# One block for the tile loop and the last 32 recurrent steps of a graph attention and LSTM kernel

### Which function is being tuned?

```python
N, D = 8192, 256
h   = layernorm(x)                       # x: 8192 x 256, adj: 8192 x 8192, f32
Wh  = h @ W
e   = leaky_relu(Wh @ a1 + (Wh @ a2).T, 0.2); masked with -9e15 where adj == 0
x   = x + elu(softmax(e, axis=1) @ Wh)
xp  = layernorm(x) @ W_ih.T + b_ih + b_hh          # 8192 x 1024
for t in range(8192):                              # LSTM over the rows
    i, f, g, o = split(xp[t] + hs @ W_hh.T)
    c  = sigmoid(f) * c + sigmoid(i) * tanh(g)
    hs = sigmoid(o) * tanh(c)
g   = argmax(hs @ W_lin.T + b_lin)                 # 0 or 1 for each row
w   = g * hs; prefix = cumsum(w) - w; suffix = total - cumsum(w)
out = x + 2 * hs + prefix * fw_att + suffix * bw_att
```

### What does the change do?

The second block is dissolved. The steps of each engine are appended to that engine's stream in the first block, under new names where a name was taken (`load` is `load_back`, `logits` is `last_logits`, `body` is `last_step`, `pick` is `last_pick_of`), otherwise unaltered, and the definitions of semaphores, banks and slots move ahead of the block. In place of the barrier stand these waits (cut to its core, with the unaltered steps left out):

```diff
             @block.sync
+                sp.wait_ge(freed, QC * L)
+                sp.wait_ge(base_stored, 16 * OFF)
+                for s in range(BACK):
+                    bases(s)
+                with sp.Fori(0, WARM // BACK - 1) as i:
+                    for s in range(BACK):
+                        load_back(BACK * i + BACK + s, s)
+
+                sp.wait_ge(bases_back, 16 * WARM)
+                sp.wait_ge(x1_stored, 16 * L)
+                sp.wait_ge(in_stored, 16 * L)
             @block.gpsimd
+                pool.sem_inc(last_pick, 3)
...
-                pool.wait_ge(base_stored, 16 * OFF)
-                pool.wait_ge(x1_stored, 16 * L)
-                pool.wait_ge(in_stored, 16 * L)
+                pool.wait_ge(freed, QC * L)
+                nc.gpsimd.memset(strict, 1.0).then_inc(tables, 1)
+                nc.gpsimd.memset(ones, 1.0).then_inc(tables, 1)
...
             @block.scalar
+                act.wait_ge(in_stored, 16 * L)
...
+                steps(act, last_step)
             @block.vector
+                def last_step(r, s, first, final):
...
+                    if first:
+                        dve.wait_ge(base_ready, L - WARM + 1)
+                        hold(dve)
+                    for k in range(KD):
+                        half = slice(k * P, (k + 1) * P)
+                        dve.wait_ge(last_cell_tanh, 2 * r + (k + 1))
+                        v.scalar_tensor_tensor(out=h_slot[u][:, half], ...
...
+                dve.sem_inc(last_out, 1)
+                steps(dve, last_step)
+                output(WARM - 1, BACK - 1)
             @block.tensor
                 logits(L - 1, L - 1 - WARM)
...
-        with nc.Block() as block:
...
                 x_part(0, 0)
-                steps(pe, body)
+                steps(pe, last_step)
                 pe.wait_ge(last_hT, 2 * WARM)
-                logits(WARM - 1, 1)
+                last_logits(WARM - 1, 1)
```

More of the change, by code:

```diff
@@ L475, in quarter, with steps, loads @@
             return raw[:, u, :, c * W:(c + 1) * W]
+        x_part_mm, gates_mm, gates_tanh = sem("x_part_mm"), sem("gates_mm"), sem("gates_tanh")
+        last_cell, last_cell_tanh, last_h = sem("last_cell"), sem("last_cell_tanh"), sem("last_h")
+        last_hT_mm, last_hT, last_logit = sem("last_hT_mm"), sem("last_hT"), sem("last_logit")
+        last_pick, last_part, last_out = sem("last_pick"), sem("last_part"), sem("last_out")
+        bases_back, tables = sem("bases_back"), sem("tables")
+        parts = [(0, 2 * D), (2 * D, 3 * D), (3 * D, G4)]
+        banks = [[ps_g[0], ps_t[0], ps_o[0]], [ps_g[1], ps_t[0], ps_o[1]]]
+        turned_of = [ps_h, ps_t[1]]
+        h_slot = [flat[:, 1024:1024 + D], h2[:, :]]
+        hT_slot = [xnT, hT]
+        PER = OFF // WARM
+        assert PER * WARM == OFF and WARM % BACK == 0
+        def steps(eng, body):
+            body(0, 0, True, False)
+            with eng.Fori(0, WARM // BACK - 1) as i:
+                for s in range(BACK):
+                    body(BACK * i + 1 + s, (1 + s) % BACK, False, False)
+            for s in range(1, BACK):
+                body(WARM - BACK + s, s, False, s == BACK - 1)
+        def loads(r, s):
+            return 16 // BACK * r + (16 - 16 // BACK * s)
         with nc.Block() as block:
@@ L513, in _, with bases, load_back @@
                     sp.dma_start(x1_slot[s], x1_dram[:, OFF + s, :]).then_inc(x1_back[s], 16)
+                def bases(r):
+                    sp.dma_start(wh[:, bass.ds(r * PER, PER), 0:D], base_dram[:, bass.ds(r * PER, PER), :]).then_inc(bases_back, 16)
+                def load_back(r, s):
+                    sp.wait_ge(x_part_mm, r - (BACK - 1))
+                    sp.dma_start(xp_slot[s], xp_dram[:, bass.ds(r + OFF, 1), :].rearrange("k o g -> k (o g)")).then_inc(xp_back[s], 16)
+                    sp.wait_ge(last_out, r - (BACK - 2))
+                    sp.dma_start(x1_slot[s], x1_dram[:, bass.ds(r + OFF, 1), :].rearrange("k o d -> k (o d)")).then_inc(x1_back[s], 16)
+                    bases(r)
+                sp.wait_ge(freed, QC * L)
[3 more added lines that the diff above has]
+                with sp.Fori(0, WARM // BACK - 1) as i:
+                    for s in range(BACK):
+                        load_back(BACK * i + BACK + s, s)
+                sp.wait_ge(bases_back, 16 * WARM)
+                sp.wait_ge(x1_stored, 16 * L)
+                sp.wait_ge(in_stored, 16 * L)
             @block.gpsimd
@@ L616, in _ @@
                 store_base(L - 1 - WARM, OFF - 1)
-                pool.wait_ge(base_stored, 16 * OFF)
-                pool.wait_ge(x1_stored, 16 * L)
-                pool.wait_ge(in_stored, 16 * L)
+                pool.wait_ge(freed, QC * L)
+                nc.gpsimd.memset(strict, 1.0).then_inc(tables, 1)
+                nc.gpsimd.memset(ones, 1.0).then_inc(tables, 1)
+                pool.wait_ge(tables, 2)
+                nc.gpsimd.affine_select(out=strict, in_=strict, compare_op=ALU.is_gt, fill=0.0,
+                                        base=0, pattern=[[1, P]], channel_multiplier=-1).then_inc(tables, 1)
             @block.scalar
@@ L728, in _ @@
                 state_turned(L - 1)
+                act.wait_ge(in_stored, 16 * L)
+                def last_step(r, s, first, final):
+                    u = s % 2
+                    for j, (lo, hi) in enumerate(parts):
+                        act.wait_ge(gates_mm, 3 * r + (j + 1))
+                        nc.scalar.activation(xp[:, lo:hi], banks[u][j][:, 0:hi - lo], ACT.Tanh).then_inc(gates_tanh, 1)
+                    for k in range(KD):
+                        act.wait_ge(last_cell, 4 * r + (k + 3))
+                        nc.scalar.activation(w1[:, k * P:(k + 1) * P], c2[:, k * P:(k + 1) * P], ACT.Tanh,
+                                             scale=0.5).then_inc(last_cell_tanh, 1)
+                    for k in range(KD):
+                        act.wait_ge(last_hT_mm, 2 * r + (k + 1))
+                        nc.scalar.copy(hT_slot[u][:, k, :], turned_of[k][:, 0:P]).then_inc(last_hT, 1)
+                steps(act, last_step)
             @block.vector
@@ L925, in _, with last_pick_of @@
                 pick(L - 1 - WARM, 1)
+                def last_pick_of(r, u):
+                    dve.wait_ge(last_logit, r + 1)
+                    v.tensor_scalar(LD, ps_x[:, 0:1], BL[:, 0:1], None, ALU.add).then_inc(last_pick, 1)
+                    dve.wait_ge(last_pick, 3 * r + 4)
+                    v.tensor_scalar(LG, ps_x[:, 1:2], BL[:, 1:2], LD, ALU.add, ALU.is_gt).then_inc(last_pick, 1)
+                    dve.wait_ge(last_pick, 3 * r + 5)
+                    v.scalar_tensor_tensor(out=S2[:, 1 - u, :], in0=h_slot[u], scalar=LG, in1=S2[:, u, :],
+                                           op0=ALU.mult, op1=ALU.add).then_inc(last_pick, 1)
@@ new lines, in output @@
+                def output(r, s):
+                    u = s % 2
+                    base_of = wh[:, bass.ds(r + OFF, 1), 0:D].rearrange("k o d -> k (o d)")
+                    dve.wait_ge(x1_back[s], loads(r, s))
+                    v.tensor_tensor(base_of, x1_slot[s], h_slot[u], ALU.add).then_inc(last_part, 1)
+                    v.tensor_tensor(w3[:, :], S2[:, u, :], fb[:, 0, :], ALU.mult).then_inc(last_part, 1)
+                    dve.wait_ge(last_part, 4 * r + 2)
+                    v.tensor_tensor(base_of, base_of, w3[:, :], ALU.add).then_inc(last_part, 1)
+                    last_pick_of(r, u)
+                    dve.wait_ge(last_pick, 3 * r + 6)
+                    v.tensor_tensor(w2[:, :], S2[:, 1 - u, :], fb[:, 1, :], ALU.mult).then_inc(last_part, 1)
+                    dve.wait_ge(last_part, 4 * r + 4)
+                    v.tensor_tensor(base_of, base_of, w2[:, :], ALU.subtract).then_inc(last_out, 1)
@@ new lines, in last_step @@
+                def last_step(r, s, first, final):
+                    u = s % 2
+                    dve.wait_ge(gates_tanh, 3 * r + 1)
+                    v.scalar_tensor_tensor(out=w1b[:, :], in0=xp[:, D:2 * D], scalar=1.0, in1=c2[:, :],
+                                           op0=ALU.add, op1=ALU.mult).then_inc(last_cell, 1)
+                    dve.wait_ge(gates_tanh, 3 * r + 2)
+                    v.scalar_tensor_tensor(out=xn[:, :], in0=xp[:, 0:D], scalar=1.0, in1=xp[:, 2 * D:3 * D],
+                                           op0=ALU.add, op1=ALU.mult).then_inc(last_cell, 1)
+                    dve.wait_ge(last_cell, 4 * r + 2)
+                    for k in range(KD):
+                        half = slice(k * P, (k + 1) * P)
+                        v.scalar_tensor_tensor(out=c2[:, half], in0=w1b[:, half], scalar=0.5, in1=xn[:, half],
+                                               op0=ALU.mult, op1=ALU.add).then_inc(last_cell, 1)
+                    if first:
+                        dve.wait_ge(base_ready, L - WARM + 1)
+                        hold(dve)
+                    for k in range(KD):
```

(32 more changed lines are left out.)

### What did one profiled run look like?

How to read it: one execution, slowest core, us unless ns; L and a number is a source line. 1 busy time by engine, 2 the same in 40 slices (tenths; PEclk the granted TensorE clock), 3 DMA queues, 4 the chain that set the end, 5 groups by cost and what they waited for, 6 DMA issues and landing times. The chain is left out here.

```text
span 2731.9 us, 40450 instructions
## 1 busy us (share of the span) xinstructions
PE 2583.7 (95%) x10904; PEld 1992.2 (73%) x10904; DVE 2386.6 (87%) x3616; ACT 2099.2 (77%) x3171; POOL 312.6 (11%) x474
## 2 busy tenths in 40 slices
PE   4769999999999999999999999999999999996994
PEld 3557777777777777777777777777777777773662
DVE  4589999999999999999999999999999999973886
ACT  2478888888888888888888888888888888862331
POOL 3400000000000000000021111111111111121000
PEclk9989999999999999999999999999999999998996
DMA  9145555555565555555555556555555665521444
GB/s 255 42 95 144 135 137 137 137 137 137 140 146 138 146 146 146 146 139 134 133 134 134 148 142 150 144 134 133 134 135 145 147 150 141 132 87 52 138 129 148
DMA packets 106915, 370.58 MB, mean 136 GB/s; under 512 B 24448, under 2 KB 57728, under 8 KB 73984
## 3 DMA queue, kind: packets, MB, share of 16 engines
q1 hardware_dynamic: 91104, 320.09, 48.8%
q0 software_dynamic: 13824, 46.15, 4.4%
q10 hardware_dynamic: 1952, 3.94, 0.5%
HBM read 315.49 MB, written 54.59 MB: 135 GB/s over the span
## 5 line engine op out<-in xcount | busy, mean ns | idle before, releaser
L934 PE MATMUL ps_o<-wh,turnd 128*128 128x257 f32 x8192 | 1848.1, 381 | 16.1 <-DVE turnd L776 16.0
L934 PEld LDWEIGHTS ps_o<-wh,turnd 128*128 128x128 f32 x8192 | 1535.5, 190 | 288.8 <-issue 47.6
L637 ACT ACTIVATE ex<-raw,small 128x512 f32<-128x512 f32 x1024 | 679.1, 712 | 166.4 <-DVE small L762 166.4
L641 ACT ACTIVATE raw<-raw,small 128x512 f32<-128x512 f32 x1024 | 678.1, 711 | 0.0
L739 DVE CUSTOM_DVE_ANT_0 raw<-t_sb,raw 128x2048 f32<-128x2048 f32 x256 | 583.7, 2281 | 94.8 <-ACT raw L627 88.1
L769 DVE TENSOR_TENSOR raw<-ex,raw 128x1024 f32<-128x1024 f32 x512 | 612.6, 1211 | 33.7 <-ACT raw L641 30.2
L627 ACT ACTIVATE raw<-raw,small 128x2048 f32<-128x2048 f32 x256 | 504.9, 1997 | 174.7 <-DMA raw<-adj 161.5
L776 DVE STREAM_TRANSPOSE turnd<-raw 128x2048 f32<-128x2048 f32 x256 | 590.1, 2305 | 2.9 <-PE ps_o L934 0.2
L955 PE MATMUL ps_g<-wih,xnT 128*128 128x512 f32 x512 | 232.5, 597 | 0.6 <-ACT xnT L652 0.6
L964 PE MATMUL ps_g<-whh,hT 128*128 128x512 f32 x512 | 230.2, 592 | 1.2 <-ACT xp L659 1.2
L955 PEld LDWEIGHTS ps_g<-wih,xnT 128*128 128x128 f32 x512 | 97.6, 191 | 98.2 <-issue 93.1
(11 more groups left out here) (182 smaller groups left out, 1769.1 us busy)
## 6 DMA issues: line engine op xcount, KB each, us to landing
raw<-adj SPq DMA_DIRECT2D x1024, 256.0 KB, 8.9
xp_dram<-xp POOLq DMA_DIRECT2D x64, 512.0 KB, 2.9
raw<-xp_dram SPq DMA_DIRECT2D x32, 512.0 KB, 3.4
wh<-x SPq DMA_DIRECT2D x32, 256.0 KB, 11.2
x_in<-x SPq DMA_DIRECT2D x64, 128.0 KB, 6.9
x_dram<-x POOLq DMA_DIRECT2D x64, 128.0 KB, 2.5
out<-wh SPq DMA_DIRECT2D x8, 1024.0 KB, 7.8
base_dram<-base POOLq DMA_DIRECT2D x32, 128.0 KB, 4.5
```

The costliest lines, as they stand in the source:

```text
L637: nc.scalar.activation(ex[:, h, g % 2, :], raw[:, u, g, c * W:(c + 1) * W], ACT.Exp, bias=BOUND1[u][:, g:g + 1], scale=1.0)
L641: last = nc.scalar.activation(piece, piece, ACT.Exp, bias=BOUND2[u][:, g:g + 1], scale=SLOPE)
L934: last = nc.tensor.matmul(ps_o[u][:, 0:D + 1], turnd[:, c % 2, b * P:(b + 1) * P], wh[:, c * BQ + b, 0:D + 1], start=c == 0 and b == 0, st ...
```

### How fast was the old version?

| | |
|---|---|
| median of 3 runs | 2731.78 us (2729.64 to 2733.15) |
| profiled execution, own time | 2733.56 us |
| its span in the trace | 2731.9 us |
| granted TensorE clock, mean | 0.98 |
| PE busy | 2583.7 us (95%) |
| DVE busy | 2386.6 us (87%) |
| ACT busy | 2099.2 us (77%) |
| POOL busy | 312.6 us (11%) |
| first matmul of the last 32 steps | starts at 2495.84 us |
| last output of those steps on DVE (L1157) | starts at 2693.70 us |

### What happened to the run time?

The edit hardly moved the run time (-0.25%).

| | before | after |
|---|---|---|
| median of 9 runs | 2730.68 us (2728.10 to 2733.15) | 2724.25 us (2719.22 to 2726.36) |
| ratio to before | | 0.9975, 95% interval 0.9965 to 0.9984 |
| profiled execution: span | 2731.9 us | 2722.6 us |
| first matmul of the last 32 steps | 2495.84 us | 2485.95 us |
| idle time of PE ahead of it | 9.88 us | 0 |

The kernel became faster by 6.4 us in the medians, and the interval of the ratio stands for 4.4 to 9.6 us. In the traces the spans differ by 9.3 us, but the profiled execution of the kernel before was a long one: its own time, 2733.56 us, lies above all nine timed runs, while that of the changed kernel, 2724.25 us, is its median. So the 9.3 us are no better measure of the gain than the medians are. The forecast was 10.2 us, and the medians fall short of it by 3.8 us.

A forecast was written before the change was run, and what follows sets the result against it. The prediction took the chain through one barrier, not any engine, as the limit where the change acts. From 2731.8 us it took 9.85 for PE's earlier start and 0.3 for the clock: 2721.6 us, range 2718.5 to 2724.5.

The forecast's parts named there:

- PE starts step 0 right behind the logits: At the start of the last 32 steps: PE's chain starts at about 2486.0 us and moves up whole, by 9.85 us.
- What the 9.88 us consist of: At the barrier before step 0: POOL issues its last `base_dram` store at 2489.25 us and awaits its landing, median 4.5 us.
- The clock, 0 to 0.6 us: On PE from step 0: with almost no idle time, the clock may rise up to 1 us earlier, giving 0 to 0.6 us.
- late reloads cost nothing: SP's reloads start near 2494 us, some 8 us after step 0; step 4, some 25 us in, isn't held up.
- The fear that longer streams would slow the tile loop: Tile or step loop pays at its branches; 0.2 us per tile takes 13 us, ending near 2735 us; slower: chance 0.02.

### Why the prediction came out on the right side, and which step of it missed

The prediction was 2721.6 us with a range of 2718.5 to 2724.5 and faster at 0.93; the first set of runs gave 2724.25, at the upper edge. That it fell inside is partly luck: the forecast started from 2731.8 us, the median of the kernel before was 2730.68 in the nine runs, and the measured ratio applied to 2731.8 would have given 2725.0, outside the range.

**That PE starts step 0 right behind the logits.** It does: 2485.95 us against 2495.84 before. This is the main cause of the measured outcome. PE had stood idle for 9.88 us ahead of the last 32 steps; in the changed kernel it doesn't stand at all, and a second profiled execution of the same program shows it again. The wait that is gone was on one barrier, and three things stood in it one behind the other: 3.3 us until POOL issued its last store, 2.1 us for its landing, and 4.5 us for a drain of POOL and the barrier. From the last write of h in the tile loop to the recurrent product of step 1 the traces have 22.7 us before and 12.8 and 12.4 us after.

**What the 9.88 us consist of.** Here a step missed. The prediction let POOL issue its last store of `base_dram` at 2489.25 us, which it did, and put the rest down to the landing of that store, with the page's median of 4.5 us, and to nothing else. The store landed in 2.0 to 2.1 us. The median belongs to a busier stage: between 2000 and 2400 us, beside the adjacency loads, 11 such stores landed in 4.5 us (median), and after 2420 us, with those loads over, the median is 2.0 us. Behind the landing came a 4.08 us drain that POOL executes at the end of the block, ahead of the barrier, once its waits are over (2491.5 to 2495.6 us), and the prediction had no term for it. The sum held because the total was taken from PE's idle time and all of its parts went. Two half changes separate the store from the drain. With no block boundary, but with PE waiting for that store, PE idled 5.37 us and the ratio was 0.9991 (0.9982 to 1.0). With the barrier and its drain kept, but POOL no longer waiting for any store, PE idled 8.26 us and the ratio was 0.9996 (0.9987 to 1.0005). Neither of the two changes takes away half of the idle time; the second shows how the two costs overlap: POOL entered its drain as it issued the store, 2.1 us ahead of where the landing would have let it, and the barrier still came 4.1 us after the issue was over. When the last store was moved from POOL to SP, POOL's drain still took 4.00 us, PE idled 8.95 us and the ratio was 0.9999 (0.9990 to 1.0008), so the drain isn't the price of a DMA just issued.

The Trainium skill, DMA: Bandwidth & Descriptors, section "Anatomy of one DMA — SWDGE (gpsimd) path", gives a DMA a fixed cost of about 2.0 us, most of it the confirmation of the write at its target, and bytes over 436 GB/s on top. By that the 128 KB of this store would take an estimated 2.3 us; the 2.0 to 2.1 us of this case's traces are a little below that. The Trainium skill, PSUM — Partial Sum Buffer, section "Engine vs sequencer instructions", says that a drain waits for the engine to go fully idle; in the kernel whose POOL waits for no store, the trace shows it ending 4.1 us after the end of the last work that POOL's rows show, a DMA issue.

**The clock, 0 to 0.6 us.** The prediction gave the shorter idle time of PE up to 0.6 us through an earlier rise of the clock. It went either way. From the start of step 0 to the recurrent product of step 1 PE took 10.43 us before, 10.63 after in the first trace and 9.88 in the second. The granted clock was 0.50 (the 1.2 GHz level) in the first 2.5 us of step 0 in both kernels, whether PE had stood for 9.88 us ahead of it or not at all, and 1.00 (2.4 GHz) when step 1 ran; the same product took 1.06 us, then 0.59. So the term is -0.2 in one execution and +0.55 in the other. The three other kernels, in which PE had stood for 5.4 to 9.0 us, took 9.8 to 10.0 us, so this looks like scatter and not like a gain from the change.

**That late reloads cost nothing.** Right, and they were less late than forecast: they began at 2491.47 us where 2494 was expected, because the landing is short. No wait of PE or DVE in these steps is put down to a DMA in either trace. From the recurrent product of step 1 to the end the changed kernel took 226.0 us and the one before 225.6.

**The size in the timed runs.** In the first set the medians differ by 6.4 us (ratio 0.9975, 0.9965 to 0.9984), 3.5 us less than at the place of the change in the traces, which lies just outside that interval. In a second set, with the program unaltered, they differ by 10.3 us (0.9962, 0.9949 to 0.9976). The two intervals, 4.4 to 9.6 us and 6.5 to 13.9 us, overlap. Six traces show where executions differ for other reasons: the setup ends anywhere from 131.2 to 135.2 us, and the tile loop takes 2344 to 2351 us. The two traces of the first set don't show the changed kernel slower in these stages by 3 us (setup 0.8 us shorter, tile loop 1.0 longer), so that the missing 3.5 us of that set are scatter is an inference from the second set, and not shown. The fear that longer streams would slow the tile loop by 0.2 us in each of 64 tiles, some 13 us, did not come true: it was 1.0 us longer with them in the first set, and in the second the changed kernel had the shortest of the four, in one trace each.

### What carries over to other kernels?

Before pricing a barrier, read the drains at the block's end for each engine, on the line of the block: the engine whose drain ends last sets the barrier, and here it was 4.1 us of GpSimd that no row of work shows. Price a DMA wait from the transfer that is waited for, not from the median of its group, which may belong to a busier stage. Where several costs lie behind each other ahead of one barrier, removing one can leave most of the wait (5.37 and 8.26 of 9.88 us here); putting the recurrence in the same block with waits of its own took PE out of all of them. When a gain is a few us in some thousand, take its size from the stage in several traces, and let the timed medians of two sets say that it is real. The profiled execution can be a long or a short one, so compare its own time with the timed runs before a difference of spans is read.

### What did the runs show of the hardware that was not expected?

POOL's drain at the end of the tile loop's block took 4.08, 4.43, 4.71 and 4.00 us in the kernel before, the changed one, the one without store waits and the one whose last store SP issued, and ended 4.1 to 4.3 us after POOL's last visible instruction or its last wait, whichever came later; it took the same when the last store of the block was issued by SP and POOL's own last DMA was 12.7 us past. In the blocks in which POOL issued no DMA at all the drain was short, as the kernel before has it at the ends of the setup and of the second block:

```profile
L188 POOLq DRAIN  x1: 686/686/686, 121.5 to 121.5; - x1
```

```profile
L1046 POOLq DRAIN  x1: 394/394/394, 2496.3 to 2496.3; - x1
```

The second of these stands behind the same three instructions of POOL (two memsets and a select) as the 4.43 us drain of the changed kernel, and POOL did sums in the setup too, so neither the last instructions nor sums make it long. That points to POOL's DMAs, however long ago they were issued, but no run took all of them away, so this stays open. The barrier itself is cheap: behind the last drain PE started within 0.3 us (2495.6 to 2495.84), and DVE restarted 0.32 us after its last output at the end of the second block.
